# Adaptive-norm transformer block: attention rounds moved between the units of the projections and of fc2, with one list of steps for all engines

### What is the reference?

```python
def reference(x, c, qkv_w, qkv_b, proj_w, proj_b, fc1_w, fc1_b, fc2_w, fc2_b, ada_w, ada_b):
    def _layernorm(x):                      # eps 1e-6
        m = jnp.mean(x, axis=-1, keepdims=True)
        v = jnp.var(x, axis=-1, keepdims=True)
        return (x - m) * jax.lax.rsqrt(v + EPS)
    def _modulate(x, shift, scale):
        return x * (1.0 + scale[:, None, :]) + shift[:, None, :]
    def _attention(x, qkv_w, qkv_b, proj_w, proj_b):
        qkv = (x @ qkv_w + qkv_b).reshape(n, t, 3, H, DH)
        q, k, v = (qkv[:, :, 0], qkv[:, :, 1], qkv[:, :, 2])
        attn = jnp.einsum('nthd,ntkd->nthk', q * DH ** (-0.5), k)
        attn = jax.nn.softmax(attn, axis=-1)
        out = jnp.einsum('nthk,ntkd->nthd', attn, v)
        out = out.transpose(0, 2, 1, 3).reshape(n, t, d)
        return out @ proj_w + proj_b
    def _mlp(x, fc1_w, fc1_b, fc2_w, fc2_b):
        h = jax.nn.gelu(x @ fc1_w + fc1_b, approximate=False)
        return h @ fc2_w + fc2_b
    ada = jax.nn.silu(c) @ ada_w + ada_b
    shift_msa, scale_msa, gate_msa, shift_mlp, scale_mlp, gate_mlp = jnp.split(ada, 6, axis=1)
    x = x + gate_msa[:, None, :] * _attention(_modulate(_layernorm(x), shift_msa, scale_msa), ...)
    x = x + gate_mlp[:, None, :] * _mlp(_modulate(_layernorm(x), shift_mlp, scale_mlp), ...)
    return x
```

### What was edited?

All engines now follow one list of steps up to the end of the kernel. What the new list holds:

- q and k are computed by features in 9 units a quarter (U); v in token-major halves of 288 features (V), 4 a quarter, so the ragged 14th feature tile and the transposes of v are gone.
- v is stored in DRAM by head and read straight into the block that the output matmul of attention uses. q, k and v are fetched for one tile of 128 tokens at a time (6 DMAs for q and k, 1 for v).
- Rounds 0 to 15 stand between the q/k/v units, one in two units, from unit 18 on. Rounds 16 to 23 stand between the parts of fc2 of quarter 0, rounds 24 to 31 between those of quarter 1.
- The layer norms' transposes, the projection (P) and the gates take turns beside the units. P is done by tile as its attention is ready.
- fc1 (M) computes two chunks into one PSUM bank; fc2 (D) runs behind it for the whole quarter, in halves of 288 columns and three parts. Gates, residual and low parts are computed in place in PSUM.
- The first two adaptive vectors are computed as columns, by matmuls with one moving column, and not as a row that is transposed.
- fc1's bias comes in by the matmul and not by ScalarE; fewer weight splits are GpSimd's (7 of them, and no loads).

```diff
-FT = 14
-GQ = 8
+QK_TILES = 9
+GT = 4
+GROUPS = NT * GT
+PAIRS = 9
+PARTS = 3
...
+ROUNDS_FROM = 18
+SPARE_BANKS = (7, 3, 4)
+ROOMS = ("S0 S1 A0 A1 A2 A3 A4 S0 S1 A0 " "G0 G1 G2 " "G3 S0 S1 G0 G1 G2 G3 S0 S1 G0 " "G1 G2 G3 S0 S1 S0 S1 S0 S1").split()
+EVACUATED = {"U": "u", "V": "v", "P": "p", "M": "m", "D": "d"}
...
 def order_of_work():
+    order, late, turns, turn_banks, last_use = [], [], [], {}, {}
+    loads = {}
+    main = []
+    for c in range(NQ):
+        main += [("U", c, f) for f in range(QK_TILES)]
+        main += [("V", TQ * c + u, h) for u in range(TQ) for h in range(2)]
+    first_m, first_d = {}, {}
+    for c in range(NQ):
+        first_m[c] = len(main)
+        main += [("M", c, m) for m in range(PAIRS)]
+        first_d[c] = len(main)
+        main += [("D", (c * TQ + u) * 2 + h, p) for u in range(TQ) for h in range(2) for p in range(PARTS)]
+    starts = [ROUNDS_FROM + 2 * i for i in range(4 * GT)]
+    starts += [first_d[0] + i for i in range(2 * GT)] + [first_d[1] + i for i in range(2 * GT)]
+    s_at, t_at, o_at = {}, {}, {}
+    for g, n in enumerate(starts):
+        apart = 2 if g < 4 * GT else 1
+        s_at[n], t_at[n + apart], o_at[n + apart + 1] = g, g, g
+    def put(*steps):
+        order.extend(steps)
+    def fill(step, a, b):
+        order.append((step, a, b))
+        order.extend(late)
+        late[:] = [(EVACUATED[step], a, b)] if step != "D" or b == PARTS - 1 else []
+    def finish_fills():
+        order.extend(late)
+        late.clear()
+    def take_turn(n, must=False):
+        step, a, b = turns[0]
+        if step == "P":
+            fill(step, a, b)
+        elif step == "w":
+            finish_fills()
+            put((step, a, b))
+        else:
+            quiet = not any(k in s_at or k - 1 in t_at for k in range(n - 1, n + 4))
+            bank = min(SPARE_BANKS if quiet else SPARE_BANKS[:1], key=lambda k: last_use.get(k, -9))
+            if n - last_use.get(bank, -9) < 2 and not must:
+                return
+            last_use[bank], turn_banks[step, a, b] = n, bank
+            put((step, a, b), (step.lower() + "e", a, b))
+        turns.pop(0)
+    def need(step, a, b, n):
+        while (step, a, b) in turns:
+            take_turn(n, True)
+    def job(j, n):
+        put(("J", j, 0))
+        later = [i for i in range(j + 1, JOBS) if ROOMS[i] == ROOMS[j]]
+        if later:
+            loads.setdefault(n + 1, []).append(later[0])
+    turn_banks.update({("L", 0, k): SPARE_BANKS[k] for k in range(3)})
+    put(("Y", 0, 0), ("W", 0, 0), ("L", 0, 0), ("L", 0, 1), ("L", 0, 2))
+    put(("B", 0, 0), ("le", 0, 0), ("B", 0, 1), ("le", 0, 1), ("B", 0, 2), ("le", 0, 2), ("B", 0, 3), ("B", 0, 4))
+    job_slots = {5: (0,), 6: (1,), 7: (5,), 8: (2,), 9: (6,), 10: (3,), 11: (7,), 12: (4,), 13: (8,), 14: (9,), 19: (10,), 21: (11,), 23: (12,),
+                 27: (13,), 29: (14,), 31: (15,), 33: (16,), 36: (17,), 38: (18,), 41: (19,), 43: (20,), 46: (21,), 48: (22,)}
+    job_slots[first_m[0]] = (23, 24, 25)
+    job_slots.update({first_m[0] + 2 + k: (26 + k,) for k in range(JOBS - 26)})
+    loads[6] = [j for j in range(7, JOBS) if ROOMS[j][0] == "G" and ROOMS[j] not in ROOMS[:j]]
+    for n, unit in enumerate(main):
+        if unit[0] == "U" and unit[2] == 0:
+            need("L", unit[1], 2, n)
+        if unit[0] == "M" and unit[2] == 0:
+            need("N", unit[1], 2, n)
+        if n in s_at:
+            put(("S", s_at[n], 0))
+        fill(*unit)
+        for j in loads.get(n, ()):
+            put(("l", j, 0))
+        if n in s_at:
+            g = s_at[n]
+            put(("E", g, 0))
+            if g % GT == GT - 1 and g // GT + 2 < NT:
+                put(("q", g // GT + 2, 0))
+        if n in t_at:
+            put(("T", t_at[n], 0), ("te", t_at[n], 0))
+        if n in o_at:
+            g = o_at[n]
+            put(("O", g, 0), ("oe", g, 0))
+            if g % GT == GT - 1:
+                t = g // GT
+                if t + 2 < NT:
+                    put(("k", t + 2, 0))
+                turns += [("X", t, 0), ("X", t, 1), ("P", t, 0), ("P", t, 1)]
+                if t % TQ:
+                    turns += [("w", t // TQ, 0)] + [("N", t // TQ, k) for k in range(3)]
+        if n < KC:
+            put(("B", 1, n))
+        for c in range(1, NQ):
+            if n == 5 + 11 * (c - 1):
+                put(("Y", c, 0))
+            if n == 7 + 11 * (c - 1):
+                put(("W", c, 0))
+                turns += [("L", c, k) for k in range(3)]
+        for j in job_slots.get(n, ()):
+            job(j, n)
+        if n == 15:
+            turns += [("G", k, 0) for k in range(3)]
+        if n == QK_TILES:
+            put(("q", 0, 0), ("q", 1, 0))
+        if n in (QK_TILES + 2, QK_TILES + 4):
+            put(("k", (n - QK_TILES) // 2 - 1, 0))
+        if turns:
+            take_turn(n)
+    finish_fills()
+    return order, turn_banks
...
-        qkv_dram = nc.dram_tensor("qkv_by_features", (NQ, 2, 3 * D, QT), F16).ap()
+        qk_dram = nc.dram_tensor("qk_by_features", (NQ, 2 * D, 2, QT), F16).ap()
+        v_dram = nc.dram_tensor("v_by_heads", (NT, HEADS, P, 2 * DH), F16).ap()
...
+        v_blk = sb("v_blk", [P, 2, TB, VB], F16)
+        qk_out = sb("qk_out", [P, 3, 2, QT], F16)
+        v_out = sb("v_out", [P, 2, HEADS, 2 * DH], F16)
+        gelu = sb("gelu", [P, 2, 2 * QT], F32)
...
         def _(sp):
-            def load_qk(c, first, end):
-                if first == 0:
-                    for u in range((c + 1) * FT - 3, (c + 1) * FT):
-                        sp.wait_ge(qkv_stored[u % 3], stores_done(u))
-                    if c >= 2:
-                        sp.wait_ge(s_mm, (c - 1) * GQ)
-                for k, r, part in ((0, 0, 1), (0, 1, 0), (0, 2, 0), (1, 0, 0), (1, 1, 0), (1, 2, 1))[first:end]:
-                    sp.dma_start(qk_in[r * DH:(r + 1) * DH, c % 2, k], by_head[c][part][k]).then_inc(qk_loaded[c % 2], 16)
-            def load_v(tile):
-                if tile >= 2:
-                    sp.wait_ge(v_mm, 4 * (tile - 1))
-                at = slice(tile % TQ * P, tile % TQ * P + P)
-                for part, row in ((1, 0), (0, DH)):
-                    sp.dma_start(v_in[row:row + DH, tile % 2, :, :], by_head[tile // TQ][part][2][:, :, at]).then_inc(v_loaded[tile % 2], 16)
...
+                if step == "u":
+                    u = a * QK_TILES + b
+                    sp.wait_ge(u_low, u + 1)
+                    sp.dma_start(qk_dram[a, b * P:(b + 1) * P], qk_out[:, u % 3, :, :]).then_inc(qk_stored[u % 3], 16)
...
+                if step == "v" and b == 1:
+                    sp.wait_ge(v_low, 2 * a + 2)
+                    sp.dma_start(v_dram[a].rearrange("h t c -> t h c"), v_out[:, a % 2, :, :]).then_inc(v_stored[a % 2], 16)
+                if step == "q":
+                    c, i = a // TQ, a % TQ
+                    for u in range((c + 1) * QK_TILES - 3, (c + 1) * QK_TILES):
+                        sp.wait_ge(qk_stored[u % 3], 16 * (u // 3 + 1))
+                    if a >= 2:
+                        sp.wait_ge(s_mm, GT * (a - 1))
+                    for k, r, part in ((0, 0, 1), (0, 1, 0), (0, 2, 0), (1, 0, 0), (1, 1, 0), (1, 2, 1)):
+                        sp.dma_start(qk_in[r * DH:(r + 1) * DH, a % 2, k], by_head[c][k][part][i]).then_inc(qk_loaded[a % 2], 16)
+                if step == "k":
+                    sp.wait_ge(v_stored[a % 2], 16 * (a // 2 + 1))
+                    if a >= 2:
+                        sp.wait_ge(o_mm, GT * (a - 1))
+                    sp.dma_start(v_blk[:, a % 2, :, 0:2 * DH], v_dram[a].rearrange("h (e j) c -> (h e) j c", e=E)).then_inc(v_loaded[a % 2], 16)
...
         def _(act):
+                if step == "v":
+                    n = 2 * a + b
+                    act.wait_ge(v_mm, n + 1)
+                    if a >= 2:
+                        act.wait_ge(v_stored[a % 2], 16 * (a // 2))
+                    act.activation(v_out[:, a % 2, 8 * b:8 * b + 8, DH:2 * DH],
+                                   ps[:, fill_bank("V", a, b), 0:HALF].rearrange("p (h d) -> p h d", d=DH),
+                                   ACT.Copy, scale=QSCALE / WSCALE).then_inc(v_high, 1)
...
+                if step == "m":
+                    n = a * PAIRS + b
+                    act.wait_ge(fc1_mm, n + 1)
+                    if n >= 2:
+                        act.wait_ge(g_low, n - 1)
+                    act.activation(gelu[:, n % 2, :], ps[:, fill_bank("M", a, b), :], ACT.Gelu, scale=1 / WSCALE).then_inc(gelu_done, 1)
...
         def _(dve):
+            def low(at, c, k, shift_row):
+                bank, s = turn_bank(at), c % 2
+                dve.wait_ge(turn_high, high_at[at] + 1)
+                for n, chunk in enumerate(chunks(k)):
+                    r, _ = low_place(s, chunk)
+                    psum = ps[r, bank, n * QT:(n + 1) * QT]
```

(163 more changed lines are left out.)

1156 lines of the change are left out of this document (439 added, 717 removed).

### What does the profiler show before the change?

One profiled execution on the slowest core, in us unless ns is written; L12 is line 12 of the kernel. 1 busy time (PEld: TensorE's weight loads), 2 busy tenths in 40 slices (PEclk: granted clock), 3 DMA queues, 4 the chain that ended last, 5 costly groups with the idle time before them and its releaser, 6 DMA issues.

```text
span 531.6 us, 11306 instructions; the slowest of 8 cores (516.6 to 531.6 us)
## 1 busy us (share of the span) xinstructions
PE 456.5 (86%) x3883; PEld 371.6 (70%) x3883; DVE 264.0 (50%) x596; ACT 183.9 (35%) x454; POOL 100.3 (19%) x87
## 2 busy tenths in 40 slices
PE   3656869799749958991989999999999999999996
PEld 0145658587548846881767778888888888888885
DVE  0573696654646825573776775535432543242223
ACT  1153442274536635661663243211311121111110
POOL 4400251203899500003630000000000000000000
PEclk9958897789779988997878999999999999999999
DMA  7999756716994579149330020001000100010001
GB/s 163 258 231 267 219 172 152 167 30 166 213 226 129 150 175 218 49 79 157 112 114 1 2 91 1 2 1 46 1 2 1 46 1 2 1 46 1 1 2 46
DMA packets 50366, 49.71 MB, mean 94 GB/s; under 512 B 13242, under 2 KB 41411, under 8 KB 50182
## 3 DMA queue, kind: packets, MB, share of 16 engines
q1 hardware_dynamic: 48886, 43.65, 33.4%
q0 software_dynamic: 1424, 5.33, 3.8%
HBM read 39.26 MB, written 9.44 MB: 92 GB/s over the span
## 4 chain that ended last, share of the span: by engine, by line
PE 59%; DMA 16%; SPq 11%; DVE 6%; issue 5%; ACT 2%; DVEq 0%; ACTq 0%
PE ps L1222 20%; PE ps L1250 19%; DMA qkv_by_features<-qkv_out 9%; PE ps L1112 6%; DMA big<-qkv_by_features 5%; SPq L481 5%; PE ps L1194 4%; PE ps L1144 3%; DMA big<-L_cond_qkv_w 2%; PE ps L1036 2%; SPq L497 2%; PE ps L1160 2%; SPq L489 2%; SPq L381 1%; DVE qkv_out L881 1%
## 5 line engine op out<-in xcount | busy, mean ns | idle before, releaser
L1250 PE MATMUL ps<-big 128*128 128x288 f16 x864 | 117.0, 286 | 0.0
L1250 PEld LDWEIGHTS ps<-big 128*128 128x128 f16 x864 | 84.4, 98 | 19.5
L771 ACT ACTIVATE big<-ps,f_bias 128x256 f32<-128x256 f32 x72 | 34.0, 474 | 169.8 <-PE ps L1222 163.5
L1112 PE MATMUL ps<-xh,big 128*128 128x256 f16 (+1 forms) x504 | 74.4, 300 | 16.3 <-DVE qkv_out L881 11.2
L984 DVE CAST big<-big 128x256 f16<-128x256 f32 x72 | 21.1, 293 | 114.2 <-ACT big L771 114.1
L1112 PEld LDWEIGHTS ps<-xh,big 128*128 128x128 f16 (+1 forms) x504 | 52.8, 107 | 27.7 <-issue 18.5
L1144 PE MATMUL ps<-big 116*128 116x128 f16 x128 | 34.9, 407 | 23.5 <-DMA big<-qkv_by_features 19.7
L1222 PE MATMUL ps<-xh,w_l 128*128 128x256 f16 x360 | 51.1, 273 | 0.0
L1222 PE MATMUL ps<-xh,w_h 128*128 128x256 f16 x360 | 51.1, 273 | 0.0
L881 DVE SCALAR_TENSOR_TENSOR qkv_out<-ps,qkv_out 128x256 f16<-128x256 f32 (+2 forms) x76 | 24.4, 346 | 46.2 <-ACT qkv_out L721 46.2
L1222 PE MATMUL ps<-xl,w_h 128*128 128x256 f16 x288 | 43.2, 273 | 0.0
(11 more groups left out here) (151 smaller groups left out, 672.6 us busy)
## 6 DMA issues: line engine op xcount, KB each, us to landing
big<-qkv_by_features SPq DMA_DIRECT2D x24, 288.0 KB
qkv_by_features<-qkv_out SPq DMA_DIRECT2D x52, 128.0 KB, 4.3
tok<-L_cond_fc_w POOLq DMA_DIRECT2D x9, 576.0 KB, 6.8
w_l<-L_cond_ada_w SPq DMA_DIRECT2D x8, 576.0 KB, 9.6
stage_gates<-L_cond_fc_w SPq DMA_DIRECT2D x6, 576.0 KB, 5.9
big<-qkv_by_features SPq DMA_DIRECT2D x16, 144.0 KB
big<-L_cond_qkv_w SPq DMA_DIRECT2D x4, 448.0 KB, 11.5
tok<-x SPq DMA_DIRECT2D x8, 216.0 KB, 14.4
```

The lines of the kernel that those rows point to most:

```text
L771: act.activation(gelu[:, m % 3, :], ps[:, fc1_bank(m), 0:QT], ACT.Gelu, bias=f_bias[:, m:m + 1], scale=1 / WSCALE).then_inc(gelu_done, 1)
L1112: last = pe.matmul(ps[0:m, bank, 0:QT], wa[:, b * P:b * P + m], xa[:, quarter(a)], start=(i == 0), stop=(i == PASSES - 1))
L1250: last = pe.matmul(ps[:, 2 * u + k, 0:HALF], ga[:, m % 3, u * P:(u + 1) * P], wa[:, m, k * HALF:(k + 1) * HALF], start=(m == 0 and i == 0) ...
```

### What were the times without the change?

| | before |
|---|---|
| time, median of 3 runs | 534.15 us (533.98 to 535.64) |
| profiled execution, span of its slowest core | 531.6 us (cores 516.6 to 531.6) |
| TensorE matmul busy | 456.5 us (86%) |
| VectorE / ScalarE / GpSimd busy | 264.0 / 183.9 / 100.3 us |
| mean granted TensorE clock, that core | 0.924 |
| DMA packets, bytes | 50366, 49.71 MB |
| packets under 512 B | 13242 |

### What was expected?

Matmuls were taken to bound the kernel behind 300 us, with TensorE partly idle and its clock lower from 53 to 300 us. Gains 12.6 + 25 + 8 + 3 less 15 gave 34 us: 534 to 500 us, range 480 to 531.

### What happened to the run time?

Change in run time: +7.7%.

The changed kernel takes 574.08 us (median of 4 runs, 571.92 to 577.97), the kernel before 534.07 us beside it. The ratio is 1.0765 with a 95% interval of 1.0708 to 1.0822: slower by 40 us. The profiled execution has a span of 576.4 us on its slowest core (564.4 to 576.4 over the cores). In some executions of every kernel the cores of one die run at a lower granted clock and take some per cent longer; the ratios leave these out.

A forecast was written before the change was run, and what follows sets the result against it.

The forecast's parts named there:

- Idle time would fall from 45.4 to some 20 us between 53 and 300 us: Before fc1, fetching by tile and work filling each round's chain would leave some 20 us of TensorE's idle time, saving 25 us.
- 15 us for new waits: A loss of 15 us: half the rounds sit between parts of fc2, and v is stored in 144-byte pieces.
- The change takes none of the fc1 and fc2 matmuls away: Behind 300 us matmuls bound the kernel, TensorE busy 226.0 of 231.6 us, and the change removes none of them.
- The clock, 8 us gained: From 53 to 300 us, fewer gaps would bring the clock nearer 1.00, saving 8 of 201.6 busy us.
- The start, 3 us gained: At the start, with DMA at 0.96, shorter column matmuls would save some 3 us.
- The transposes of v, 12.6 us: The 128 transposes of v would go, saving 12.6 us of TensorE.
- DMA as the danger, full engines and rounds that wait for their tile, 540 us: Tile fetches and weight loads fill DMA; first stages take 40 us more, ending at 540 us; slower overall had chance 0.12.

The follow-up runs named there:

- the three edits of order together: Changed kernel with v's fetches later in SyncE's list, output matmuls one unit later and weight splits first at the start; 592.86 us, 1.1012 times the kernel before.

### Why was the prediction wrong?

I forecast a gain of 34 us, to 500 us; the kernel became 40 us slower, 574.08 us against 534.07 us (ratio 1.0765). The main cause is the way by which values leave and come back: v is stored in pieces of 144 bytes, and SyncE, which issues all these transfers from one ordered list, waits until such a store has landed while finished q/k units stand behind it. With v's store in rows, v's fetches later in the list, the fetches of q and k in rows, and the first weight splits ahead of the first layer-norm parts, the kernel took 548.47 us (1.0226): 70% of the loss came back. Ahead of the first fc1 unit v's rows alone were worth 15.8 us, v's later fetches alone 7.3 us and the earlier start 4.5 us; the reads of q and k had no share. The rows put wrong values into attention, so they price the small pieces and are no finished kernel. The second cause is idle time beside fc2: behind the first fc1 unit TensorE stood idle for 22.9 us, where it had stood idle for 0.7 us, and 22.4 us of it were left in the 548.47 us kernel.

- **Idle time would fall from 45.4 to some 20 us between 53 and 300 us: the step that failed.** The wait for a whole quarter's q and k, 19.7 of the 23.5 us before the score matmuls, did go. But TensorE's waits for a q/k unit to be copied out rose from 8.5 to 37.7 us (median of the cores), 31.9 us of it at once on the slowest core, and idle time over the whole span rose from 75.1 to 132.3 us. I had looked at what a fetch costs the reader, and not at what stands behind a store in the list of the engine that issues it.
- **15 us for new waits: a term that was mis-sized.** The waits in a round, for the exponentials or their low parts, rose from 2.3 to 31.6 us (median of the cores). Two thirds of them (21.7 us) stood before the output matmuls of attention, all ahead of the first fc1 unit, where I had not looked for them; some 10.6 us stood before the transposes of the exponentials, beside fc2, where I had. The output matmuls stand one unit behind those transposes, with ScalarE's copy and VectorE's subtraction in between, in lists that hold other work ahead of them. Moving the output matmuls one unit on took their wait away and raised those for the attention output and its transposes: the sum of TensorE's waits stayed (118.6 and 117.9 us), and the part behind the first fc1 unit grew by 15 us on the two cores that can be compared at nearly equal clock. Moving ScalarE's copy forward took the wait away too, made the wait for the exponentials beside fc2 longer and cost 7.8 us more there. So this is no single wrong place in a list. In the 548.47 us kernel 34.2 us of these waits are left, 10.0 us of them beside fc2. No run took them all away, so what that kernel still loses is located, most of it in idle time beside fc2, and its cause is not shown.
- **"The change takes none of the fc1 and fc2 matmuls away": right, and I drew too little from it.** TensorE worked 226.0 of 231.6 us there, so there was no idle time for the 16 rounds and the half of the projection to fill. Moved there they cost their time in full and their waits too: the part behind the first fc1 unit grew from 222.9 to 294.6 us, some 50 us of it matmuls and 22 us idle time. A gain could only come from the part ahead, where TensorE had idle time. To make up for the 72 us it had to shrink by more than that, and it shrank by 24.6 us, since its idle time grew by 30 us (66.2 to 96.3). With the transfers and the start mended it shrank by 51.7 us (295.7 to 244.0).
- **The clock, 8 us gained: wrong in sign.** It fell as idle time grew. Between 53 and 300 us the mean granted clock went from 0.87 to 0.81, and nine matmuls after the gap of 31.9 us took 2.08 us where the nine before it took 1.15 us.
- **The start, 3 us gained: wrong.** The first q/k/v unit starts at 46.0 us and not at 35.6 us. The matmuls with one moving column are many (120 against 30 of the row form), each with an f32 weight load, and are busy for 26.5 us against 12.9; the transposes of the first layer norm begin at 34.6 and not at 28.1 us (medians). Behind them the weight splits stand after the layer-norm parts on ScalarE and VectorE; with the splits first the unit starts at 41.5 us.
- **The transposes of v, 12.6 us: right as a term.** They are gone. That TensorE's busy time fell by just as much, from 456.5 to 444.1 us on the slowest cores, is in part luck: the column matmuls added some 11 us to it (26.5 us against 12.9 and some 2 for the row's transposes), and the ragged feature tile and the clock changed it too.
- **DMA as the danger, full engines and rounds that wait for their tile, 540 us: the right danger by the wrong way.** TensorE's waits hold next to nothing for a round's fetch of q and k (0.2 us on one core); the store of v held SyncE's list, and with it the stores of q and k. I counted 28,000 packets more (measured 80,121 against 50,366) and priced all alike. The store of v in pieces of 144 bytes, 15,360 packets more than in rows, cost some 18 us (the kernel with v's store in rows took 1.0421 and not 1.0765 times the time before, (1.0765 - 1.0421) x 534 us). With v in rows, 25,920 packets fewer in the fetches of q and k changed nothing measurable (1.0401 against 1.0421, each good to about 0.01; the first fc1 unit at 255.2 and 255.3 us). The Trainium skill, page "DMA: Bandwidth & Descriptors", section "Specifications", says that a transfer needs 512 bytes for line rate and that SDMA does a read-modify-write below this. The store agrees that small pieces are slow: 11.2 us from issue to landing in pieces of 144 bytes, 3.6 us in rows of 2304 bytes; what the engine does with them is not to be seen here. For the reads no run here shows a cost.

### What carries over to other kernels?

Before work is moved beside another stage, look whether TensorE is idle there: in a stage that it fills, moved work costs its full time and brings its chains along. Count what stands behind each wait in the list of the engine that issues transfers: a fetch should stand late enough that its own store has landed without a wait, and a store in small pieces should be made a store in rows where that can be done. Whether it pays to take the small pieces into v's fetch in its place no run here tried; the 256-byte fetches of q and k cost nothing measurable. And where a wait in a chain over three engines is moved by a change of order, add up all the waits of TensorE before and after, since the sum may stay.

### What did the runs show of the hardware?

- Two kernels of the same matmuls ran fc1 at different granted clocks. With O (the output matmuls of attention) one unit later the clock was 0.81 for whole stages in which TensorE was busy throughout (244 matmuls in 32.0 us), where the changed kernel had 1.00 (143 in 15.57 us). That is neither of the two levels of 1.2 and 2.4 GHz. The Trainium skill, page "TensorE: Matmul & The Clock Gate", section "Seeing it yourself", tells of a peak-current limit that takes a whole die to 13/16 of the clock once three of its cores run dense matmuls. The level agrees, as 13/16 is 0.81; the condition does not. All eight cores of the kernel before ran fc1 and fc2 at a granted clock of 1.00 for 222.9 us in its profiled execution. And with the three edits of order together, two cores of one die had 1.00 and the other two 0.81 in about the same 10 us, all with TensorE busy throughout (the rows are of cores 1 and 2):

```profile
390.00:400.00 10.00, 10.00 (x94) 9.06 (x92) 6.79 (x15) 4.50 (x9) 0.00 (x0) 1.00 0.01 2
```
```profile
390.00:400.00 10.00, 10.00 (x79) 8.45 (x77) 6.73 (x16) 3.00 (x6) 0.00 (x0) 0.81 0.01 2
```

  Whether the order of steps brings this clock on is open: the kernel before, too, had one execution with a mean clock of 0.78 to 0.79 on every core (588 us).
- With v in rows, 25,920 packets fewer in reads of 256 bytes did not move the time; 15,360 packets fewer in stores of 144 bytes did.
- An issue can hold its engine while the DMA engines are full. One issue of a 128 KB store took 9.56 us, right behind two stores of v in pieces of 144 bytes and with the DMA share at 1.21 over those 10 us; the median of its kind in the changed kernel is 0.394 us. Over the eight cores the longest such issue took 5.9 to 10.1 us in that kernel and 2.1 to 4.4 us with v in rows.
